# A gated delta-rule layer with mixture of experts: the next batch's projections and convolutions placed between the solve's products, its norms and scaling placed inside the recurrence, Gram product and output projection swapped

### What does this kernel compute?

```python
# B=4 batches, T=512 tokens, D=256, H=8 heads of 32, 4 convolution taps
q = l2norm(short_conv_silu(x @ Wq, conv_q)); k = l2norm(short_conv_silu(x @ Wk, conv_k))
v = short_conv_silu(x @ Wv, conv_v);         beta = sigmoid(x @ Wb)
# q is scaled by 32 ** -0.5; per head, over the tokens in order:
u = beta_t * (v_t - k_t @ S);  S = S + outer(k_t, u);  o_t = q_t @ S
o = o * rsqrt(mean(o * o) + 1e-5) * norm_w
x1 = layernorm(x + o @ Wo)
# 8 experts (256 -> 176 -> 256), the best two of a softmax router, renormalised
y = sum_e combine[:, e] * ((silu(x1 @ Wg[e]) * (x1 @ Wu[e])) @ Wd[e])
out = layernorm(x1 + y)
```

### Which lines change?

For batches that have a next one: x is transposed and split at the start of the body, and not at the end of the solve. One projection follows each half of each of the three rounds of products, and the seventh follows the last, in the banks `pg`; ScalarE and VectorE take them between their own parts of the solve. Expert steps 18 to 26 lie in the recurrence beside chunks 4 to 12; 27 and 28 follow the outputs. The norms, roots, scaling and transposes of the next batch lie in the recurrence at fixed chunks on VectorE. The roots of the o norm are worked apart from those of k, q and v. The Gram product comes ahead of the output projection, and the small inversion comes ahead of the residual sum. In the last batch, steps 18 to 24 take the places of the projections, and 25 to 33 lie in the recurrence. New buffers (`right1`, `Y`, `btr`, `v_prods`, two rows of `o_eps`) replace shared ones.

```diff
-        PROJECT_AT = {1: 0, 2: 1, 3: 2, 4: 3, 5: 4, 6: 5, 8: 6}
-        BETA_AT = 2
-        CONVOLVE_AT = {3 + n: (2 * n, 2 * n + 1) for n in range(6)}
-        EXPERT_AT = {c: 22 + c - 8 for c in range(8, NC - 1)}
         AT_STAGE = [0, 1, 1, 1,  2, 2, 2, 2, 2, 2, 1]
-        TO_TOKENS_AT = {11: 0, 12: 1, 13: 2}
-        TAIL = 29
-
+        SOLVE = 18
+        GRAM, OUT = 29, 31
+
+        def expert_at(c, prepares):
+
+            return (SOLVE if prepares else SOLVE + 7) + c - 4 if 4 <= c < 13 else None
+
+        def after_recurrence(prepares):
+            return SOLVE + 9 if prepares else SOLVE + 16
...
-        def bank_of(n):
-
-            return 1 + (n + 2) % 3
+            return v_prods[:, k * T:(k + 1) * T]
+
+        def proj_bank(b, n):
+
+            return pa[:, 1 + (n + 2) % 3, :] if b is FIRST else pg[n % 2][:]
...
             def x_transposes(b):
+                if b is not FIRST:
+                    pe.wait_ge(s["A_done"], b)
+                    pe.wait_ge(s["pt_done"], b)
...
             def gram(b):
...
                     pe.wait_ge(s["proj_free"], 5)
                     pe.wait_ge(s["v_products"], HG)
                 else:
-                    pe.wait_ge(s["x1_done"], b)
+                    pe.wait_ge(s["otok_done"], HG * b)
...
+                def between(n):
+                    if prepares:
+                        projection(b + 1, n)
+                    else:
+                        steps(step, SOLVE + n, SOLVE + n + 1)
+
                 pe.wait_ge(s["Rk_done"], b + 1)
                 pe.wait_ge(s["Rv_done"], b + 1)
                 pe.wait_ge(s["A_done"], b + 1)
                 pe.wait_ge(s["pt_done"], b + 1)
+                if prepares:
+                    pe.wait_ge(s["xT_lo_done"], KT * (b + 2))
                 pe.wait_ge(s["TT_done"], b + 1)
                 for r in range(4):
                     for g in range(8 * r, 8 * r + 8):
                         last = by_head(pa64[:, g, :], TTr, g, R[:, g, :])
                     last.then_inc(s["mm2_done"], 1)
+                    if r % 2:
+                        between(r // 2)
                 pe.wait_ge(s["kn_done"], b + 1)
                 for r in range(4):
                     pe.wait_ge(s["wu_done"], 4 * b + r + 1)
                     for g in range(8 * r, 8 * r + 8):
                         last = by_head(pa64[:, g, :], kn, g, WU[:, g, :])
                     last.then_inc(s["mm4_done"], 1)
-                steps(step, 20, 22)
+                    if r % 2:
+                        between(2 + r // 2)
                 pe.wait_ge(s["pm_done"], b + 1)
                 for r in range(4):
                     pe.wait_ge(s["m_done"], 4 * b + r + 1)
...
                     for g in range(8 * r, 8 * r + 8):
                         last = by_head(pa64[:, g, :], pt, g, WU[:, g, :])
                     last.then_inc(s["mm3_done"], 1)
-                pe.wait_ge(s["qe_done"], 4 * (b + 1))
-                pe.wait_ge(s["pu_done"], 4 * (b + 1))
-                if prepares:
-                    x_transposes(b + 1)
+                    if r % 2:
+                        between(4 + r // 2)
+                between(6)
...
             def recurrence(b, step, prepares):
                 pe.wait_ge(s["mt_done"], b + 1)
+                pe.wait_ge(s["qe_done"], 4 * b + 1)
+                pe.wait_ge(s["pu_done"], 4 * b + 1)
                 for c in range(1, NC - 1):
                     pe.wait_ge(s["s_done"], (NC - 1) * b + c)
                     for hg in range(HG):
                         at = (c % 2) * HG * C + hg * C
                         last = by_head(pa[:, 0, at:at + C], Mt, hg * NC + c, S_all[:, hg, c, :])
                     last.then_inc(s["rec_done"], 1)
-                    if prepares and c in PROJECT_AT:
-                        projection(b + 1, PROJECT_AT[c])
-                    if step and c in EXPERT_AT:
-                        step(EXPERT_AT[c])
+                    if prepares and c == 3:
+                        pe.wait_ge(s["proj_free"], 5 * (b + 2))
+                        pe.wait_ge(s["v_products"], HG * (b + 2))
+                    if step and expert_at(c, prepares):
+                        step(expert_at(c, prepares))
 
             def outputs(b, prepares):
-                if prepares:
-                    pe.wait_ge(s["proj_free"], 5 * (b + 2))
-                    pe.wait_ge(s["v_products"], HG * (b + 2))
...
-            def out_projection(b):
+            def out_projection(b, prepares):
                 if b is FIRST:
                     pe.wait_ge(s["split_ok"], 2)
+                if prepares:
+                    pe.wait_ge(s["A_done"], b + 2)
+                    pe.wait_ge(s["pt_done"], b + 2)
                 pe.wait_ge(s["otok_done"], HG * (b + 1))
                 pe.wait_ge(s["of_lo_done"], b + 1)
...
             def body(b, prepares, step):
-                steps(step, EARLY, 18)
-                if step:
-                    pe.wait_ge(s["TT_done"], b + 1)
-                steps(step, 18, 20)
+                if prepares:
+                    x_transposes(b + 1)
+                steps(step, EARLY, SOLVE)
                 solve(b, step, prepares)
                 recurrence(b, step, prepares)
                 outputs(b, prepares)
-                steps(step, TAIL, STEPS)
-                out_projection(b)
+                first = after_recurrence(prepares)
+                steps(step, first, GRAM)
                 if prepares:
                     gram(b + 1)
+                steps(step, max(first, GRAM), OUT)
+                out_projection(b, prepares)
+                steps(step, max(first, OUT), STEPS)
                 x2_transposes(b)
                 router(b)
                 if b is FIRST:
...
+            def tap(b, j, hg):
+                n = HG * j + hg
+                act.wait_ge(s["proj_ready"], 7 * b + n + 2)
+                ins = act.activation(y[:, j, hg * T:(hg + 1) * T], proj_bank(b, n + 1), ACT.Copy, scale=taps[:, j, hg, TAPS - 1:TAPS])
+                if j < 2:
+                    ins.then_inc(s["tap_done"], 1)
+                else:
+
+                    for shift in range(1, TAPS):
+                        ins = act.activation(v_product(b, hg, shift), proj_bank(b, n + 1), ACT.Copy, scale=taps[:, j, hg, TAPS - 1 - shift:TAPS - shift])
+                    ins.then_inc(s["v_products"], 1)
...
             def take_solved(b, step, prepares):
-                steps(step, 18, 20)
+                def between(n):
+                    if not prepares:
+                        steps(step, SOLVE + n, SOLVE + n + 1)
+                    elif n:
+                        tap(b + 1, *divmod(n - 1, HG))
+
                 for r in range(4):
                     act.wait_ge(s["mm2_done"], 4 * b + r + 1)
                     act.activation(WU[:, 8 * r:8 * r + 8, :], pa64[:, 8 * r:8 * r + 8, :], ACT.Copy).then_inc(s["wu_done"], 1)
+                    if r % 2:
+                        between(r // 2)
                 for r in range(4):
                     act.wait_ge(s["m_done"], 4 * b + r + 1)
                     act.activation(Nst[:, 8 * r:8 * r + 8, :], pa64[:, 8 * r:8 * r + 8, C:2 * C], ACT.Copy).then_inc(s["n_done"], 1)
-                steps(step, 20, 22)
+                    if r % 2:
+                        between(2 + r // 2)
                 for r in range(4):
                     act.wait_ge(s["qe_done"], 4 * b + r + 1)
                     act.activation(PU[:, 8 * r:8 * r + 8, :], pa64[:, 8 * r:8 * r + 8, C:2 * C], ACT.Copy).then_inc(s["pu_done"], 1)
-                if prepares:
-                    x_split(b + 1)
+                    if r % 2:
+                        between(4 + r // 2)
+                between(6)
 
             def normalise_o(b):
                 act.wait_ge(s["otok_done"], HG * (b + 1))
...
                     act.activation(PIECES[j][0], slot(j), ACT.Copy).then_inc(s["high_done"], 1)
...
-                steps(step, EARLY, 18)
+                if prepares:
+                    x_split(b + 1)
+                steps(step, EARLY, SOLVE)
                 if step is None:
                     high_parts(1)
                     high_parts(2)
                 take_solved(b, step, prepares)
                 if prepares:
-                    taps_and_silu(b + 1)
-                steps(step, 22, 25)
-                if prepares:
-                    silu(b + 1, 2)
-                steps(step, 25, 27)
-                if prepares:
-                    square(b + 1, 0)
-                steps(step, 27, 28)
-                if prepares:
-                    square(b + 1, 1)
-                steps(step, 28, TAIL)
-                if prepares:
-                    square(b + 1, 2)
-                steps(step, TAIL, TAIL + 2)
+                    tanh_beta(b + 1)
+                    silu(b + 1, 0)
+                    silu(b + 1, 1)
+                for c in range(1, NC - 1):
+                    if step and expert_at(c, prepares):
```

(184 more changed lines are left out.)

19 lines of the change are left out of this document (8 added, 11 removed).

### What does the profiler show before the change?

How to read it: one execution, slowest core, us unless ns; L and a number is a source line. 1 busy time by engine, 2 the same in 40 slices (tenths; PEclk the granted TensorE clock), 3 DMA queues, 4 the chain that set the end, 5 groups by cost and what they waited for, 6 DMA issues and landing times.

```text
span 683.6 us, 17273 instructions
## 1 busy us (share of the span) xinstructions
PE 449.2 (66%) x7736; PEld 394.7 (58%) x7736; DVE 430.5 (63%) x877; ACT 185.2 (27%) x362; POOL 107.0 (16%) x70
## 2 busy tenths in 40 slices
PE   3503007751757878977679769966788668649994
PEld 2303006531747765766578656756677657548993
DVE  4686992578978735669996346689977322654223
ACT  1622202261121232630322225521212301213231
POOL 2304740042105000402131001221050000000000
PEclk9956558975769998997788988998799979768999
DMA  4031300002000000011000000001001000000000
GB/s 136 0 112 47 84 0 5 2 2 63 3 0 1 1 5 2 1 33 33 32 1 0 4 3 1 11 24 33 1 0 32 5 2 3 1 31 1 1 0 32
DMA packets 14826, 12.80 MB, mean 19 GB/s; under 512 B 2080, under 2 KB 14752, under 8 KB 14752
## 3 DMA queue, kind: packets, MB, share of 16 engines
q1 hardware_dynamic: 13200, 11.67, 5.6%
q10 hardware_dynamic: 1552, 0.03, 0.1%
HBM read 9.60 MB, written 2.10 MB: 17 GB/s over the span
## 4 chain that ended last, share of the span: by engine, by line
PE 50%; DVE 35%; issue 8%; ACT 4%; POOL 2%; DMA 1%; DVEq 0%; ACTq 0%
PE pa L338 13%; PE py L469 9%; DVE big L241 8%; PE pg L330 6%; PE pg L332 5%; PE pg L331 5%; PE pa L330 3%; PE pa L331 2%; PE pa L332 2%; PE ph L459 2%; POOL y L698 2%; DVE h L1148 1%; DVE xT_lo L1066 1%; DVE big L920 1%; DVE flipped L993 1%
## 5 line engine op out<-in xcount | busy, mean ns | idle before, releaser
L330 PE MATMUL pg<-gu_hi,x2T_hi 128*128 128x352 f32 x256 | 100.8, 394 | 36.3 <-DVE h L1148 25.7
L1148 DVE SCALAR_TENSOR_TENSOR h<-pg,cw,sg 128x176 f32<-128x176 f32 x128 | 49.9, 398 | 77.1 <-ACT sg L605 59.2
L605 ACT ACTIVATE sg<-pg 128x176 f32<-128x176 f32 x128 | 40.4, 317 | 190.3 <-PE pg L332 189.0
L469 PE MATMUL py<-wd_all,hT 128*128 128x256 f32 x352 | 90.9, 405 | 1.6 <-issue 1.6
L331 PE MATMUL pg<-gu_lo,x2T_hi 128*128 128x352 f32 x256 | 88.8, 347 | 0.0
L332 PE MATMUL pg<-gu_hi,x2T_lo 128*128 128x352 f32 x256 | 88.4, 345 | 0.0
L330 PEld LDWEIGHTS pg<-gu_hi,x2T_hi 128*128 128x128 f32 x256 | 53.4, 208 | 46.0 <-DVE h L1148 29.8
L469 PEld LDWEIGHTS py<-wd_all,hT 128*128 128x128 f32 x352 | 70.8, 208 | 10.9 <-issue 1.9
L331 PEld LDWEIGHTS pg<-gu_lo,x2T_hi 128*128 128x128 f32 x256 | 53.6, 210 | 0.7
L332 PEld LDWEIGHTS pg<-gu_hi,x2T_lo 128*128 128x128 f32 x256 | 53.3, 208 | 0.0
L338 PE MATMUL pa<-R,flipped 32*32 32x64 f32 x1024 | 17.9, 231 | 47.1 <-DVE flipped L993 44.4
(11 more groups left out here) (188 smaller groups left out, 871.7 us busy)
## 6 DMA issues: line engine op xcount, KB each, us to landing
y<-in_L_attn_hidden_states SPq DMA_DIRECT2D x8, 512.0 KB, 3.9
out_x<-y SPq DMA_DIRECT2D x4, 512.0 KB, 3.2
h<-in_L_ffn_Wg SPq DMA_DIRECT2D x8, 176.0 KB, 2.5
h<-in_L_ffn_Wu SPq DMA_DIRECT2D x8, 176.0 KB, 2.6
wd_all<-in_L_ffn_Wd SPq DMA_DIRECT2D x1, 1408.0 KB, 7.8
big<-in_L_attn_Wk SPq DMA_DIRECT2D x1, 256.0 KB, 4.8
big<-in_L_attn_Wq SPq DMA_DIRECT2D x1, 256.0 KB, 5.2
big<-in_L_attn_Wv SPq DMA_DIRECT2D x1, 256.0 KB, 5.6
```

The costliest lines, as they stand in the source:

```text
L330: pe.matmul(dst, a_hi, b_hi, start=first, stop=False)
L469: last = pe.matmul(py[:, 0:D], hT[:, at, f - f0, :], wd_all[:, f, :], start=f == 0, stop=f == FT - 1)
L605: act.activation(sg[:, e % 2, :], pg[e % 2][:, 0:I], ACT.Silu).then_inc(s["silu2_done"], 1)
L1148: dve.scalar_tensor_tensor(h[:, e * I:(e + 1) * I], pg[e % 2][:, I:2 * I], cw[:, t, e:e + 1], sg[:, e % 2, :], ALU.mult, ALU.mult).then_in ...
```

### What were the times without the change?

| | before |
|---|---|
| time, median of 3 runs | 687.68 us (686.48 to 688.66) |
| profiled execution, its own time | 685.32 us |
| span of the profiled execution | 683.6 us |
| mean granted TensorE clock | 0.833 |
| TensorE busy | 449.2 us (66%) |
| VectorE busy | 430.5 us (63%) |
| ScalarE busy | 185.2 us (27%) |
| GpSimd busy | 107.0 us (16%) |

### What was expected?

No engine full; waits chain through TensorE between products, VectorE behind outputs. Gains of 9 us in each of batches 1 and 2, 7 in batch 0, 2 in the last: 687.7 - 27 = about 661; said 663, range 643 to 682.

### Faster or slower?

The changed kernel takes 700.03 us (median of 4 runs, 699.65 to 706.88); the kernel before took 688.17 us beside it (686.48 to 689.81). The ratio is 1.02, with a 95% interval of 1.0148 to 1.0253, which lies above 1: slower, where faster was forecast. The profiled execution took 699.84 us.

A forecast was written before the change was run, and what follows sets the result against it.

The forecast's parts named there:

- the front gains: Inverse to outputs: 66 us become 57 to 60, by moving x's turn, filling TensorE's and VectorE's waits, two steps leaving.
- the price of the steps and of the score copy: Behind the outputs: two expert steps between output copy and root cost 4 us; scores' copy before o copy, 1 us.
- 6 us leave the tail: Behind the outputs, VectorE's chain loses some 6 us of scaling and transposes; after costs some 2 us remain.
- the inversion cancel: Small inversion moves in front of the residual sum and out from between router and routing, so it cancels.
- The clock as a rival: Whole kernel: denser TensorE work can lower the granted clock, so 663 us was said instead of about 661.
- 7 us in batch 0 and 2 in the last: Batch 0 gains 7 us, its recurrence becoming VectorE-bound but tail shedding the same work; last batch 2, only expert steps moving.
- The other side: In-order coupling in solve and recurrence loses 1 to 2 us a step, giving about 700 us; slower had chance 0.09.

### Why was the prediction wrong?

**Main cause.** The change made the kernel slower (700.0 us instead of 688.2) because it put work that VectorE must wait for in front of the serial chain behind the outputs: two expert steps before the roots of the o norm, and, with Gram product and output projection swapped, the score copies, the small inversion and the last expert steps before the split of o, the residual sum and the layer norm. With the two steps alone put back ahead of the outputs the kernel took 687.9 us (1.0042 instead of 1.02 of the kernel before); with the order of the tail restored as well it took 674.4 us (0.9829). So the two steps cost about 12 us and the tail about 14, while the rest, projections between the solve's products and norms inside the recurrence, is worth about 12 us.

**Mostly wrong: the front gains.** The prediction said 66 us from inverse to outputs would become 57 to 60. To the end of the output copies, 67.9 us became 64.3 in batch 2 and 62.8 in batch 1. Most of that is not the front's work: the outputs' products, two expert steps fewer, end 63.6 us after the inverse of batch 2 instead of 64.6, and 62.0 instead of 63.9 in batch 1. The rest is the place of the copy. In the kernel before, VectorE took the h of another expert step first and copied 2 us after the products were there; in the changed kernel it copies at once. First the kernel before, then the changed one, then the changed one with the two steps and the tail put back:

```profile
442.84 1.19 PE L338 MATMUL pa<-systems,flipped 32*32 32x32 f32 x116 [1.11 <-issue]
445.70 0.40 DVE L1148 SCALAR_TENSOR_TENSOR h<-pg,cw,sg 128x176 f32<-128x176 f32 x1 [0.91 <-ACT sg L605]
446.02 1.28 DVE L1042 TENSOR_TENSOR zb<-pa,big 128x512 f32<-128x512 f32 x2
```
```profile
447.79 1.59 PE L341 MATMUL pa<-systems,flipped 32*32 32x32 f32 x99 [1.40 <-issue]
```
```profile
437.46 1.83 PE L341 MATMUL pa<-systems,flipped 32*32 32x32 f32 x121 [2.09 <-issue]
```

In the last of them the products end 64.2 us after the inverse and the copy, behind an h again, 68.1 us. The prediction had credited some 4 us for the two expert steps (about 2 us each) that leave this stretch. They were worth nothing: with both put back alone the copies still end at 64.3 us and the products at 63.6. TensorE was no longer the limit there: in the recurrence it was busy 26.7 of 37.8 us, against 37.0 of 41.8 in the kernel before, while each chunk's state sum stood on VectorE behind a norm or a wait. Moving the first two transposes two chunks later took some 5 us off the whole kernel (694.8 us). A step that leaves an engine with idle time frees nothing.

**Wrong: the price of the steps and of the score copy.** The prediction set 4 us for the two steps between output copy and root. In the kernel before, the sum that opens the roots began 1.1 us after the copy, in the changed one 6.9 us after: 5.8 us. It set 1 us for the copy of the scores; from the end of o's transpose to the end of its split the changed kernel takes 5.7 us, and 2.4 us with the old order: 3.3 us. So 5 us a batch were charged for some 9.

**Wrong: 6 us leave the tail.** The work did leave VectorE, but most of it had run beside work of TensorE that is nearly as long. With the old order restored, from the end of o's transpose to the end of the residual sum, 11.4 us became only 9.0, and VectorE waits 3.4 us there for TensorE's last down projection. In the changed kernel the small inversion (4.3 us from 469.29 to 473.58 us) stands before the residual sum, and the same stretch takes 11.9 us. The prediction let the inversion cancel, because it also left the stretch from x2 to routing weights. That stretch went only from 13.5 to 13.2 us. In windows of the two kernels (start:end, us, busy us of each engine, granted clock, DMA share, GB/s), before and then changed:

```profile
473.50:487.00 13.50, 7.52 (x44) 7.00 (x44) 12.27 (x42) 5.32 (x8) 2.37 (x1) 0.83 0.08 29
```
```profile
487.90:501.10 13.20, 10.97 (x44) 10.12 (x44) 5.09 (x17) 4.62 (x7) 0.00 (x0) 0.50 0.08 28
```

VectorE sheds 7.2 us of work and gains 0.3 us of time. In the kernel before it read the router's products at 482.64 us, 3.4 us after they were done; in the changed one it waits 5.4 us for them, since the same 44 matmuls take 11.0 us at a granted clock of 0.50, the lower level of 1.2 GHz, after TensorE had idled 7.87 us. The Trainium skill, "TensorE: Matmul & The Clock Gate", Part 1, says that the array's clock falls to half when it has been idle; the rows agree. The output projection shows the same: its matmuls follow each other every 0.21 us after 5.15 us of idle time, and every 0.12 us in the kernel before, where TensorE came to it from the down projection.

**The clock as a rival.** The mean clock by itself does not explain the loss: it was 0.813 both in the changed kernel's profiled execution (699.8 us) and in that with the two steps put back (691.6 us), and the kernel before took 689.2 us in an execution at 0.814. The prediction added 2 us because denser TensorE work could lower the clock. No run shows that: in the changed kernel TensorE was busy throughout 425 to 435 us at a clock of 1.00, and the low levels read here follow idle time.

**Not priced at all: what stands before the layer norm.** The layer norm also normalises the previous batch's expert output, so on VectorE it waits for the last expert step. In the kernel before, these steps ended before the output projection, and the Gram product ran under the layer norm, free. The swap put the last six steps behind the output projection: residual sum to x2 grew from 7.1 to 12.9 us in batch 2. Neither putting the steps alone in front (700.9 us) nor the split of o alone before the score copies (692.5 us with the two steps ahead, against 687.9) helped: the first lets TensorE wait 4.8 us for an h behind the split, the second puts the score copy and a wait for ScalarE in front of the residual sum instead. Only the whole order restored gives it back. How its 14 us divide between the score copies, the inversion and the last steps was not separated.

**Wrong: 7 us in batch 0 and 2 in the last.** Batch 0, which has no expert steps, lost 2.7 us (131.8 to 134.5), nearly all of it between its routing weights and the end of batch 1's inverse (39.0 to 41.7 us; 42.5 with steps and tail restored). The last batch stayed where it was (159.5 and 159.8). The cause of the loss in batch 1's inversion stays open: the next batch's x is transposed there now, but the same work under batch 2's inversion cost nothing (38.0 and 37.9 us).

**Where the 12 us of the rest come from.** With steps and tail restored, batches 1 and 2 take 3.3 and 3.4 us less than in the kernel before, and 3.0 of them lie between copied outputs and the split of o: the split itself takes 1.23 us instead of 2.93, the scaling of v is gone from in front of it (0.7 us) and the roots are narrower (0.5 us). The last batch gives 4.3 us, batch 0 nothing. The gain is real, but it is not where the prediction looked for it.

**The other side.** The prediction gave the slower outcome 700 us and the right kind of reason, in-order coupling, but placed it in the solve and the recurrence and gave it 0.09. That its figure is the measured one is luck: that place costs 4 to 5 us; the larger part sits behind the outputs, which the prediction had counted as a gain.

### What carries over to other kernels?

Before moving work off a chain that one engine drives, ask which other engine's unfinished work will then stand in that engine's queue ahead of the chain's next link; in-order queues charge the full wait, not the instruction's own 0.4 us. Count a removed operation as gain only where no other engine's equally long work runs beside it, and a departing step only where its engine has no idle time. Read a stretch by the end of its products as well as by the copy that follows: the copy's place in the queue can pass for a gain. When one change holds several moves, time them apart: here one part was worth 1.7% and was buried under two others.

### What did the runs show of the hardware?

The same split of o (128x1024, from SBUF into SBUF) took 2.53 us in the changed kernel, where it began at 466.22 us while GpSimd's mask product ran from 465.31 for 2.35 us, and 1.23 us with the tail restored, where GpSimd stood still. In the kernel before it took 2.93 us, from 456.89, beside GpSimd's scaling of k, from 455.96 for 2.77 us. GpSimd in the changed kernel and in the kernel before:

```profile
465.31 2.35 POOL L725 TENSOR_TENSOR tok<-tok,causal 128x1024 f32<-128x1024 f32 x1 [24.20 <-ACT tok L597]
...
455.96 2.77 POOL L323 TENSOR_TENSOR R<-tok,nbeta 128x1024 f32<-128x1024 f32 x1
```

The Trainium skill, "SBUF — State Buffer", section "SBUF: two separate sides", says that VectorE and GpSimd share a port pair that one instruction holds to its end. The rows agree: in both cases the split ends 1.1 us after GpSimd's instruction (468.75 after 467.66, 459.82 after 458.73), about the time that it takes alone. In the recurrence, where GpSimd scales k, the scaling of q took 2.48 us in batch 2, against 1.17 us behind the outputs of the kernel before. A norm moved to a place where GpSimd works costs more than it did alone, and a split from which GpSimd's work has been moved away costs less.
